# A second home for the router's slots, token numbers and scales, and a second semaphore for their scatters

## The chip, the cores and the metric

One core of a Trainium2 chip runs the whole program. The metric is the device time of one execution in microseconds. All times below are from one profiled execution of the kernel before, unless they are called runs. The engines are named as the trace names them: PE is the matrix engine, DVE the vector engine, ACT the scalar engine, POOL the engine that also issues indirect transfers, SP the engine that issues the plain ones.

## What is computed

A gated cross-attention block and a mixture-of-experts feed-forward block over 16 sequences of 100 tokens, 512 wide, all in float32:

```
x = x + tanh(g_xattn) * cross_attention(layernorm(x), context)     # 16 heads of 32, causal
route = sigmoid(layernorm(x) @ router_w)                           # 8 experts
e, p = argmax(route), max(route)                                   # one expert per token
x = x + tanh(g_ffn) * p * ((silu(h @ gate_w[e]) * (h @ up_w[e])) @ down_w[e]),   h = layernorm(x)
```

The experts are 512 -> 1024 -> 512. Each product of float32 matrices is made of three matmuls of split operands (a high part and a low part of each).

## The kernel before

The kernel has two stages. The **attention stage** goes through the 16 sequences in 4 chunks of 4 (chunk number `c`, sequence `i` in the chunk, 400 tokens a chunk). Behind the attention of each sequence come a projection (`project_part`, matmuls from `wo_hi`/`wo_lo`), the residual sum (`residual`, which needs a piece `xr` of the input that SP loads), a second layer norm and the router. The **expert stage** starts when all 1600 tokens have a place: tokens are gathered by expert in units of 216, and SP streams the experts' weights into `staging` from the last chunk on.

The order of the work on each engine is written out by hand, a call per line; engines wait for each other by semaphores alone. An engine works its calls off in that order, so a call that waits holds all behind it.

For chunks 0 to 2 (`whole`) the router's work on DVE is `choose` (10 steps: sigmoid, maximum, winner, and in step 7 the token's scale, in step 8 its number) and `place` (6 steps: rank of the token in its expert, hence a slot number). It leaves three small tiles: `scale`, `tok_i` and `slot_i`. POOL then issues four scatters (`scatter_row`: token numbers into a table in DRAM, at the rows that `slot_i` names) and some calls later one store of the scales (`store_scale`). All of these read the small tiles when they run, so the tiles may not be written again before they have landed. One set of the three tiles serves chunks 0, 1 and 2, and a second one chunk 3, whose first three sequences and last one are routed apart (`last_parts`). All scatters and stores count on one semaphore, `tok_scattered`; step 7 of `choose` for chunk `c` waits until it has counted everything of the chunks before.

For chunk 2 there is a special tail. Its scales are stored by SP (L451) and not by POOL; SP first waits for its four scatters, and at L450 loads the slots of the first unit (`idx_now`). With these POOL gathers that unit's tokens of the first three chunks early (`gather_early`, L532), so that the expert stage can start soon after chunk 3's last token is known. On POOL's list stand, in this order: chunk 2's scatters, `root_rows` for chunk 3's first three sequences (L519), a clearing of the target, `gather_early`, `root_rows` for chunk 3's last sequence (L519), chunk 3's scatters.

On DVE, around step 7 for chunk 2:

```
settled(choose, 2, whole, 6)
inverse(3, 14)
settled(choose, 2, whole, 7)
settled(choose, 2, whole, 8)
inverse(3, 15)
settled(choose, 2, whole, 9)
settled(place, 2, whole, 0)
low_output(3, 2)
```

`low_output(3, 2)` makes the low part `ao_lo` that the projection of sequence 2 of chunk 3 waits for on PE.

Of the kernel before, what the change touches and what calls it, by code (L numbers as in the profile page):

```python
# [21 lines left out]
F32 = mybir.dt.float32  # L22
# [45 lines left out]
def flamingo_block(nc, x, ctx, g_xattn, g_ffn, Wq, Wkv, Wout, router_w, gate_w, up_w, down_w, out):  # L68
# [41 lines left out]
    with st:  # L110
# [132 lines left out]
        class Part:  # L243


            def __init__(self, number, first, stop, bank):
                self.number, self.first, self.stop, self.count = number, first, stop, stop - first
                self.batches = slice(first, stop)
                self.scale, self.slot_i, self.tok_i = (b[stop - first < CB] for b in (scales, slots, toks))
# [8 lines left out]
                self.rank = self.rank_from[first].rearrange("p (i e) -> p i e", e=E)  # L258

# [67 lines left out]
        tok_scattered = Signal(sem("tok_scattered"), 16 * (CB + 1), 16 * 3)  # L327
# [42 lines left out]
        def _(sp):  # L370
# [78 lines left out]
            sp.wait_ge(tok_scattered.sem, tok_scattered.after(NCH - 2, 16 * CB))  # L449
            sp.dma_start(idx_now[0:TR], token_table[0:CAP, :].rearrange("(p t) o -> p (t o)", p=TR)).then_inc(early_loaded, 16)  # L450
            sp.dma_start(x1_rows[bass.ds((NCH - 2) * CT, CT), H:XW].rearrange("(i s) d -> s i d", s=S), whole.scale[0:S]  # L451
# [19 lines left out]
        def _(pool):  # L471
# [64 lines left out]
            def scatter_row(part, i):  # L536
                nc.gpsimd.indirect_dma_start(token_table, bass.IndirectOffsetOnAxis(ap=part.slot_i[0:S, i:i + 1], axis=0),
                                             part.tok_i[0:S, i:i + 1], None).then_inc(tok_scattered.sem, 16)

            def scatter_tokens(c, part):  # L540

                if c == 0:
                    pool.wait_ge(tok_scattered.sem, tok_scattered.after(0, 0))
                pool.wait_ge(slots_done.sem, slots_done.after(c, part.number + 1))
                pool.sem_inc(wait_passed, 1)
                for i in range(part.first, part.stop):
                    scatter_row(part, i)

            def scatter_token(c, part, i):
# [3 lines left out]
                scatter_row(part, i)  # L553

            def store_scale(c, part):
                nc.gpsimd.dma_start(x1_rows[bass.ds(c * CT, CT), H:XW].rearrange("(i s) d -> s i d", s=S), part.scale[0:S]
                                    ).then_inc(tok_scattered.sem, 16)
# [85 lines left out]
            nc.gpsimd.dma_start(token_table.rearrange("(p n) o -> p (n o)", p=P), empty[:]).then_inc(tok_scattered.sem, 16)  # L643
            nc.gpsimd.dma_start(unit_table[0:E, :], first_rows[:]).then_inc(tok_scattered.sem, 16)
# [1968 lines left out]
```

## Time and profile before

| what | value |
|---|---|
| runs of the kernel | 491.4, 493.29, 493.5 us; median 493.29 |
| time of the profiled execution | 491.52 us |
| its span in the profile | 489.8 us (1.72 us lie around it) |
| mean granted clock of PE | 0.99 |
| first matmul of the expert stage | 228.15 us from the span's start |

In a timeline each row gives the start, the duration, the engine, the source line, the operation, what it writes and reads, and in square brackets the time for which the engine had been idle before it and what ended that. In a stretch's row a granted clock of 1.00 is 2.4 GHz on PE and 0.50 is 1.2 GHz.

### The profile page before, as it was taken

How to read it: one execution, taken by the hardware profiler on the slowest of the kernel's cores; microseconds unless marked ns; L12 is line 12 of the kernel's file. 1: busy time of each engine (PE TensorE's matmuls, PEld its weight loads, DVE VectorE, ACT ScalarE, POOL GpSimd, SP SyncE). 2: the span in 40 equal slices, each digit the busy share in tenths (PEclk: the TensorE clock that was granted, in tenths of full speed). 3: DMA queues.
4: the chain of work that ended last, by engine and by line, in shares of the span. 5: the costliest groups of instructions: out<-in, count | busy, mean ns of one | idle time of the engine just before them, and what ended most of it. 6: DMA issues, size and time to landing. Idle time of an engine off the chain costs nothing.

```text
span 489.8 us, 11483 instructions
## 1 busy us (share of the span) xinstructions
PE 462.4 (94%) x3921; PEld 393.6 (80%) x3921; DVE 361.6 (74%) x707; ACT 308.8 (63%) x877; POOL 181.4 (37%) x220
## 2 busy tenths in 40 slices
PE   6987999999999989698999999999999999999994
PEld 6866888877788757487888888989888988889893
DVE  3767586767856887376778878788787877887873
ACT  1668767877767777153666656666665756666660
POOL 7157224743376376443423213322141222321121
PEclk9999999999999999799999999999999999999998
DMA  8620301320042039526667777868877797777651
GB/s 230 192 70 18 83 5 36 102 86 19 25 126 56 5 111 207 148 58 156 174 204 251 222 251 198 267 208 262 245 225 218 223 288 224 246 223 252 187 184 33
DMA packets 60184, 77.37 MB, mean 158 GB/s; under 512 B 6450, under 2 KB 41872, under 8 KB 60144
## 3 DMA queue, kind: packets, MB, share of 16 engines
q1 hardware_dynamic: 54320, 66.92, 46.1%
q0 software_dynamic: 5824, 9.93, 7.1%
q8 instruction: 23, 0.38, 0.3%
q14 instruction: 17, 0.14, 0.1%
HBM read 67.49 MB, written 10.21 MB: 159 GB/s over the span
## 4 chain that ended last, share of the span: by engine, by line
PE 64%; DVE 11%; ACT 9%; DMA 8%; issue 5%; SPq 1%; POOL 1%; DVEq 0%; ACTq 0%; POOLq 0%
PE bank L1880 10%; PE bank L1881 9%; PE bank L1882 9%; PE gate_banks L2135 7%; PE up_banks L2135 7%; ACT pr L844 4%; DMA staging<-in_L_ffn_up_w 3%; PE gate_banks L2137 3%; PE bank L1989 3%; PE up_banks L2137 3%; PE gate_banks L1976 2%; PE bank L1999 2%; DVE wq_lo L1127 2%; DMA x_rows<-scale 2%; DMA staging<-in_L_xattn_Wq 2%
## 5 line engine op out<-in xcount | busy, mean ns | idle before, releaser
L1127 DVE TENSOR_TENSOR gu_lo<-staging,gu_hi 128x1024 fp32r<-128x1024 f32 x64 | 78.2, 1223 | 17.1 <-ACT gu_hi L797 17.0
L502 POOL TENSOR_TENSOR pn<-pr,inv 100x400 f32<-100x400 f32 x64 | 54.4, 854 | 81.1 <-DVE inv L1378 76.7
L2135 PE MATMUL gate_banks<-x_hl,gu_hi 128*128 128x432 f32 x256 | 81.6, 373 | 0.7 <-DVE x_hl L1127 0.7
L2135 PE MATMUL up_banks<-x_hl,gu_hi 128*128 128x432 f32 x256 | 81.2, 372 | 0.0
L797 ACT ACTIVATE gu_hi<-staging 128x1024 fp32r<-128x1024 f32 x64 | 67.4, 1054 | 7.9 <-DMA staging<-in_L_ffn_gate_w 7.1
L2137 PE MATMUL gate_banks<-x_hl,gu_lo 128*128 128x216 f32 x256 | 67.3, 263 | 0.0
L2137 PE MATMUL up_banks<-x_hl,gu_lo 128*128 128x216 f32 x256 | 67.2, 262 | 0.0
L797 ACT ACTIVATE wkv_hi<-qT 128x432 fp32r<-128x432 f32 x32 | 18.1, 566 | 69.2 <-DVE qT L1436 69.2
L2135 PEld LDWEIGHTS gate_banks<-x_hl,gu_hi 128*128 128x128 f32 x256 | 48.1, 188 | 5.2 <-issue 0.9
L1880 PE MATMUL bank<-wq_hi,wkv_hi 128*108 128x512 f32 x128 | 51.1, 399 | 1.2 <-DVE wkv_lo L1127 0.7
L1882 PE MATMUL bank<-wq_hi,wkv_lo 128*108 128x512 f32 x128 | 50.4, 393 | 0.0
L1881 PE MATMUL bank<-wq_lo,wkv_hi 128*108 128x512 f32 x128 | 50.3, 393 | 0.0
L2135 PEld LDWEIGHTS up_banks<-x_hl,gu_hi 128*128 128x128 f32 x256 | 48.1, 188 | 2.5
L2137 PEld LDWEIGHTS gate_banks<-x_hl,gu_lo 128*128 128x128 f32 x256 | 48.9, 191 | 0.9
L2137 PEld LDWEIGHTS up_banks<-x_hl,gu_lo 128*128 128x128 f32 x256 | 48.9, 191 | 0.0
L844 ACT ACTIVATE pr<-gate_banks,nmx 100x100 f32<-100x100 f32 x128 | 42.1, 359 | 5.0 <-DVE nmx L1372 4.4
L1127 DVE TENSOR_TENSOR wq_lo<-staging,wq_hi 128x1024 fp32r<-128x1024 f32 x32 | 39.1, 1223 | 8.2 <-ACT wq_hi L797 8.2
L844 ACT ACTIVATE pr<-up_banks,nmx 100x100 f32<-100x100 f32 x128 | 42.5, 368 | 1.5 <-POOL pn L502 0.8
L1383 DVE COPY pT<-bank 100x400 f32<-100x400 f32 x64 | 35.0, 564 | 5.9 <-PE bank L1989 5.2
L1127 DVE TENSOR_TENSOR wkv_lo<-qT,wkv_hi 128x432 fp32r<-128x432 f32 x32 | 19.5, 609 | 20.2 <-ACT wkv_hi L797 20.2
L593 POOL DMA_INDIRECT out_x<-xn,idx_now x16 | 16.6, 1038 | 47.4 <-DVE xn L1452 31.1
L797 ACT ACTIVATE wq_hi<-staging 128x1024 fp32r<-128x1024 f32 x32 | 33.5, 1045 | 0.0
(298 smaller groups left out, 1107.7 us busy)
## 6 DMA issues: line engine op xcount, KB each, us to landing
staging<-in_L_ffn_gate_w SPq DMA_DIRECT2D x32, 512.0 KB, 5.9
staging<-in_L_ffn_up_w SPq DMA_DIRECT2D x32, 512.0 KB, 7.2
staging<-in_L_ffn_down_w SPq DMA_DIRECT2D x32, 512.0 KB, 4.3
x_rows<-x SPq DMA_DIRECT2D x8, 800.0 KB
xr<-in_x SPq DMA_DIRECT2D x16, 200.0 KB
xt<-in_x SPq DMA_DIRECT2D x3, 768.0 KB
staging<-in_L_xattn_Wq SPq DMA_DIRECT2D x1, 1024.0 KB, 8.4
x<-in_L_xattn_Wout SPq DMA_DIRECT2D x1, 1024.0 KB, 11.3
```

The costliest lines, as they stand in the source:

```text
L502: nc.gpsimd.tensor_tensor(pn[0:S, (c * NT + n) % DEEP], pr[0:S, n % 2], inv[0:S, n % HP].unsqueeze(2).to_broadcast([S, HP, S]), ALU.mult). ...
L593: nc.gpsimd.indirect_dma_start(of, bass.IndirectOffsetOnAxis(ap=idx_now[0:TR, t:t + 1], axis=0), rows[0:TR, t, :], None, bounds_check=T - ...
L797: return nc.scalar.activation(dst, src, ACT.Copy)
L844: ins = nc.scalar.activation(pr[0:S, n % 2, h, :], score_b[n % HP][0:S, h * S:(h + 1) * S], ACT.Exp, bias=nmx[0:S, n % HP, h:h + 1], accum ...
L1127: return nc.vector.tensor_tensor(dst, src, hi.bitcast(F32), ALU.subtract)
L1383: nc.vector.tensor_copy(pT[0:S, n % KEEP], turn_b[n % 2][0:S, 0:KC * S].rearrange("p (h s) -> p h s", h=KC)).then_inc(pT_copied.sem, 1)
L1880: nc.tensor.matmul(dst, a[0], b[0], start=first, stop=False)
L1881: nc.tensor.matmul(dst, a[0], b[1], start=False, stop=False)
L1882: return nc.tensor.matmul(dst, a[1], b[0], start=False, stop=last)
L1989: ins = nc.tensor.transpose(turn_b[n % 2][0:S, h * S:(h + 1) * S], pn[0:S, (c * NT + n) % DEEP, h, :], ident[0:S, 0:S])
L2135: nc.tensor.matmul(pair[:, m, 0:2 * CAP], gu_hi[:, s, w, k, r], x_hl[:, :, k, 0:CAP], start=k == 0, stop=False, skip_group_check=True)
L2137: ins = nc.tensor.matmul(pair[:, m, 0:CAP], gu_lo[:, s, w, k, r], x_hi[:, k, 0:CAP], start=False, stop=k == KC - 1, skip_group_check=True)
```

## The change

Chunks 0 to 2 get two sets of the three small tiles, set 0 for even chunks and set 1 for odd ones; chunk 3's parts keep a set of their own, now number 2. `Part.scale`, `Part.slot_i` and `Part.tok_i` become functions of the chunk. The one semaphore becomes three: `tables_filled` for the three transfers that fill the tables at the start, and `tok_scattered[0]` and `tok_scattered[1]` for the scatters and scale stores of even and of odd chunks. Step 7 of `choose` waits from chunk 2 on only, for the chunk two before. What SP and POOL wait for later is the same as before, told by two semaphores in place of one.

```diff
-        scales = [sb(f"scale{i}", [P, CB, XW - H], F32) for i in range(2)]
-        slots = [sb(f"slot{i}", [P, CB], I32) for i in range(2)]
-        toks = [sb(f"tok{i}", [P, CB], I32) for i in range(2)]
+        scales = [sb(f"scale{i}", [P, CB, XW - H], F32) for i in range(3)]
+        slots = [sb(f"slot{i}", [P, CB], I32) for i in range(3)]
+        toks = [sb(f"tok{i}", [P, CB], I32) for i in range(3)]
...
-                self.scale, self.slot_i, self.tok_i = (b[stop - first < CB] for b in (scales, slots, toks))
+                self.homes = (0, 1) if self.count == CB else (2, 2)
...
+            def scale(self, c):
+                return scales[self.homes[c % 2]]
...
-        tok_scattered = Signal(sem("tok_scattered"), 16 * (CB + 1), 16 * 3)
+        tables_filled = sem("tables_filled")
+        tok_scattered = [Signal(sem(f"tok_scattered{i}"), 16 * (CB + 1)) for i in range(2)]
...
-            sp.wait_ge(tok_scattered.sem, tok_scattered.after(NCH - 2, 16 * CB))
+            sp.wait_ge(tok_scattered[1].sem, tok_scattered[1].after(1, 0))
+            sp.wait_ge(tok_scattered[0].sem, tok_scattered[0].after(1, 16 * CB))
...
-                    pool.wait_ge(tok_scattered.sem, tok_scattered.after(0, 0))
+                    pool.wait_ge(tables_filled, 48)
...
-            pool.wait_ge(tok_scattered.sem, tok_scattered.after(NCH, -32))
+            pool.wait_ge(tok_scattered[0].sem, tok_scattered[0].after(1, 16 * CB))
+            pool.wait_ge(tok_scattered[1].sem, tok_scattered[1].after(1, 16 * CB))
...
-            pool.wait_ge(tok_scattered.sem, tok_scattered.after(NCH, -16))
+            pool.wait_ge(tok_scattered[1].sem, tok_scattered[1].after(2, 0))
...
-                    if part is whole:
-                        dve.wait_ge(tok_scattered.sem, tok_scattered.after(c, 0))
-                    add(nc.vector.tensor_scalar(part.scale[0:S, b], prob[0:S, b].unsqueeze(2).to_broadcast([S, n, XW - H]),
+                    if part is whole and c >= 2:
+                        dve.wait_ge(tok_scattered[c % 2].sem, tok_scattered[c % 2].after(c // 2, 0))
+                    add(nc.vector.tensor_scalar(part.scale(c)[0:S, b], prob[0:S, b].unsqueeze(2).to_broadcast([S, n, XW - H]),
```

No instruction moves on any engine; the counts on PE, DVE and SP stay 1437, 487 and 87 rows. What differs is what some rows wait for (line numbers grow by 10 to 12). On DVE, around step 7 of `choose` for chunk 2 (the row that writes `scale`), before:

```order
L1226 TENSOR_TENSOR hot<-cand,best 100x32 [waits dve_chain]
L1378 RECIPROCAL inv<-tot 100x4 [waits probs,exp_done]
L1232 TENSOR_SCALAR scale<-prob,tanh_f 100x32 [waits tok_scattered,dve_chain]
L1235 CAST tok<-tok_f 100x4 [waits dve_chain]
L1378 RECIPROCAL inv<-tot 100x4 [waits probs,exp_done]
L1237 TENSOR_SCALAR tok_f<-tok_f 100x4 [waits dve_chain]
L1245 TENSOR_TENSOR pos<-bank,next_slot 100x32 [waits rank_ready,dve_chain]
L1127 TENSOR_TENSOR ao_lo<-bank,ao_hi 128x400 [waits ao_hi_done]
```

and the same place of the kernel with the change:

```order
L1238 TENSOR_TENSOR hot<-cand,best 100x32 [waits dve_chain]
L1390 RECIPROCAL inv<-tot 100x4 [waits probs,exp_done]
L1244 TENSOR_SCALAR scale<-prob,tanh_f 100x32 [waits tok_scattered0,dve_chain]
L1247 CAST tok<-tok_f 100x4 [waits dve_chain]
L1390 RECIPROCAL inv<-tot 100x4 [waits probs,exp_done]
L1249 TENSOR_SCALAR tok_f<-tok_f 100x4 [waits dve_chain]
L1257 TENSOR_TENSOR pos<-bank,next_slot 100x32 [waits rank_ready,dve_chain]
L1139 TENSOR_TENSOR ao_lo<-bank,ao_hi 128x400 [waits ao_hi_done]
```

The order is the same; the row that writes `scale` waits for the even chunks' semaphore, that is for chunk 0's transfers, where it waited for chunk 1's.

On SP, at the load of the first unit's slots (`idx_now`), before:

```order
L396 DMA xr<-in_x 100x512 [waits x1_done]
L433 DMA staging<-in_L_ffn_up_w 128x4x256 [waits w_lo1,s_ready]
L433 DMA staging<-in_L_ffn_down_w 128x2x512 [waits w_lo2]
L396 DMA xr<-in_x 100x512 [waits x1_done]
L450 DMA idx_now<-token_table 108x2 [waits tok_scattered]
L451 DMA x_rows<-scale 100x4x8
```

and with the change:

```order
L406 DMA xr<-in_x 100x512 [waits x1_done]
L443 DMA staging<-in_L_ffn_up_w 128x4x256 [waits w_lo1,s_ready]
L443 DMA staging<-in_L_ffn_down_w 128x2x512 [waits w_lo2]
L406 DMA xr<-in_x 100x512 [waits x1_done]
L461 DMA idx_now<-token_table 108x2 [waits tok_scattered0,tok_scattered1]
L462 DMA x_rows<-scale 100x4x8
```

Here one wait has become two, at the same place.

## Rows read from the trace of the kernel before

**Rows 1.** The page: the span, and the chain that ended last, by line.

```profile
span 489.8 us, 11483 instructions
...
PE bank L1880 10%; PE bank L1881 9%; PE bank L1882 9%; PE gate_banks L2135 7%; PE up_banks L2135 7%; ACT pr L844 4%; DMA staging<-in_L_ffn_up_w 3%; PE gate_banks L2137 3%; PE bank L1989 3%; PE up_banks L2137 3%; PE gate_banks L1976 2%; PE bank L1999 2%; DVE wq_lo L1127 2%; DMA x_rows<-scale 2%; DMA staging<-in_L_xattn_Wq 2%
```

**Rows 2.** The chain that ended last, 186 to 262: start, duration, what.

```profile
191.86 8.71 DMA x_rows<-scale
```

**Rows 3.** All instructions that write or read the scale tiles.

```profile
L1232 DVE TENSOR_SCALAR scale<-prob,tanh_f x5: 228/231/241, 124.7 to 223.0; 100x32 f32<-100x32 f32 x3, 100x24 f32<-100x24 f32 x1, 100x8 f32<-100x8 f32 x1
...
its engine sat idle before it (us, times) until:
  DMA x_rows<-scale: 4.9, 1
```

**Rows 4.** Timeline of DVE around step 7 for chunk 2.

```profile
195.54 0.19 DVE L1226 TENSOR_TENSOR hot<-cand,best 100x32 bf16<-100x32 f32 x1
...
200.67 0.24 DVE L1232 TENSOR_SCALAR scale<-prob,tanh_f 100x32 f32<-100x32 f32 x1 [4.85 <-DMA x_rows<-scale]
...
201.46 0.56 DVE L1127 TENSOR_TENSOR ao_lo<-bank,ao_hi 128x400 fp32r<-128x400 f32 x1
...
207.32 0.75 DVE L1187 SCALAR_TENSOR_TENSOR x<-bank,tanh_x,xr 100x512 f32<-100x512 f32 x1 [2.42 <-PE bank L1882]
207.99 1.04 DVE L1383 COPY pT<-bank 100x400 f32<-100x400 f32 x2
```

**Rows 5.** Timeline of ACT: the high part that `ao_lo` is made from.

```profile
195.99 0.52 ACT L797 ACTIVATE ao_hi<-bank 128x400 fp32r<-128x400 f32 x1
```

**Rows 6.** Timeline of PE: two projections, the wait, and the experts' first matmul.

```profile
188.71 0.45 PE L1880 MATMUL bank<-wo_hi,ao_hi 128*100 128x512 f32 x1
...
191.33 0.40 PE L1882 MATMUL bank<-wo_hi,ao_lo 128*100 128x512 f32 x1
...
196.95 0.51 PE L2066 MATMUL gate_banks<-ident,x 100*128 100x100 f32 x4
202.08 0.75 PE L1880 MATMUL bank<-wo_hi,ao_hi 128*100 128x512 f32 x1 [4.62 <-DVE ao_lo L1127]
...
209.46 0.89 PE L1999 MATMUL bank<-pT,v 100*32 100x100 f32 x32
...
228.15 0.46 PE L2135 MATMUL gate_banks<-x_hl,gu_hi 128*128 128x432 f32 x1 [0.42 <-DVE x_hl L1127]
```

**Rows 7.** Busy time by stretch: length, PE, PEld, DVE, ACT, POOL, clock, DMA share, GB/s.

```profile
198.00:201.00 3.00, 0.00 (x0) 0.00 (x0) 0.30 (x2) 0.00 (x0) 0.00 (x0) 0.84 0.88 241
201.00:204.00 3.00, 1.92 (x5) 1.35 (x6) 2.42 (x11) 0.00 (x0) 1.27 (x2) 0.50 0.36 125
204.00:207.00 3.00, 3.00 (x9) 2.00 (x8) 0.90 (x2) 0.00 (x0) 2.39 (x3) 0.52 0.07 7
```

**Rows 8.** SP's timeline (xr), and landings of the weight loads issued just before and after it.

```profile
188.54 0.64 SPq L396 DMA_DIRECT2D xr<-in_x  x1
...
staging<-in_L_ffn_gate_w SPq DMA_DIRECT2D x1, 512.0 KB, 12.6
...
staging<-in_L_ffn_up_w SPq DMA_DIRECT2D x1, 512.0 KB, 13.4
```

**Rows 9.** POOL's timeline: chunk 2's first and last scatter, second early gather, last sequence's root.

```profile
203.59 1.06 POOL L537 DMA_INDIRECT token_table<-tok,slot  x1 [1.46 <-DVEq L1253]
...
207.52 0.98 POOL L537 DMA_INDIRECT token_table<-tok,slot  x1 [0.30 <-issue]
...
215.19 1.08 POOL L532 DMA_INDIRECT xn<-x_rows,idx_now  x1 [0.30 <-issue]
218.90 1.66 POOL L519 TENSOR_TENSOR norm_rstd<-norm_var,minus_half 100x1 f32<-100x1 f32 x1 [2.63 <-DVEq L1318]
```

**Rows 10.** Landings of one scatter each, issued at 187.28 and at 207.52.

```profile
token_table<-tok,slot POOLq DMA_INDIRECT x1, 8.0
...
token_table<-tok,slot POOLq DMA_INDIRECT x1, 2.6
```

**Rows 11.** SP's timeline: the load of the first unit's slots.

```profile
210.13 0.32 SPq L450 DMA_DIRECT2D idx_now<-token_table  x1
```

More of the change, by code:

```diff
@@ L258, in __init__, with slot_i, tok_i @@
                 self.rank = self.rank_from[first].rearrange("p (i e) -> p i e", e=E)
+            def scale(self, c):
+                return scales[self.homes[c % 2]]
+            def slot_i(self, c):
+                return slots[self.homes[c % 2]]
+            def tok_i(self, c):
+                return toks[self.homes[c % 2]]
         whole = Part(0, 0, CB, misc_b)
@@ L448, in _ @@
             load_residual(NCH - 1, 3)
-            sp.wait_ge(tok_scattered.sem, tok_scattered.after(NCH - 2, 16 * CB))
+            sp.wait_ge(tok_scattered[1].sem, tok_scattered[1].after(1, 0))
+            sp.wait_ge(tok_scattered[0].sem, tok_scattered[0].after(1, 16 * CB))
             sp.dma_start(idx_now[0:TR], token_table[0:CAP, :].rearrange("(p t) o -> p (t o)", p=TR)).then_inc(early_loaded, 16)
-            sp.dma_start(x1_rows[bass.ds((NCH - 2) * CT, CT), H:XW].rearrange("(i s) d -> s i d", s=S), whole.scale[0:S]
+            sp.dma_start(x1_rows[bass.ds((NCH - 2) * CT, CT), H:XW].rearrange("(i s) d -> s i d", s=S), whole.scale(NCH - 2)[0:S]
                          ).then_inc(scale_stored, 16)
@@ L546, in scatter_tokens @@
                 for i in range(part.first, part.stop):
-                    scatter_row(part, i)
+                    scatter_row(c, part, i)
             def scatter_token(c, part, i):
@@ L552, in scatter_token @@
                     pool.sem_inc(wait_passed, 1)
-                scatter_row(part, i)
+                scatter_row(c, part, i)
             def store_scale(c, part):
-                nc.gpsimd.dma_start(x1_rows[bass.ds(c * CT, CT), H:XW].rearrange("(i s) d -> s i d", s=S), part.scale[0:S]
-                                    ).then_inc(tok_scattered.sem, 16)
+                nc.gpsimd.dma_start(x1_rows[bass.ds(c * CT, CT), H:XW].rearrange("(i s) d -> s i d", s=S), part.scale(c)[0:S]
+                                    ).then_inc(tok_scattered[c % 2].sem, 16)
             def gather_tokens(u):
@@ L642, in _ @@
             pool.wait_ge(consts, CONSTS)
-            nc.gpsimd.dma_start(token_table.rearrange("(p n) o -> p (n o)", p=P), empty[:]).then_inc(tok_scattered.sem, 16)
-            nc.gpsimd.dma_start(unit_table[0:E, :], first_rows[:]).then_inc(tok_scattered.sem, 16)
-            nc.gpsimd.dma_start(unit_table[E:UNITS_MAX, :], first_rows[0:UNITS_MAX - E, :]).then_inc(tok_scattered.sem, 16)
+            nc.gpsimd.dma_start(token_table.rearrange("(p n) o -> p (n o)", p=P), empty[:]).then_inc(tables_filled, 16)
+            nc.gpsimd.dma_start(unit_table[0:E, :], first_rows[:]).then_inc(tables_filled, 16)
+            nc.gpsimd.dma_start(unit_table[E:UNITS_MAX, :], first_rows[0:UNITS_MAX - E, :]).then_inc(tables_filled, 16)
             root_first(0)
@@ L1285, in choose_rows @@
                 if part.number == 0:
-                    chain.add(nc.vector.tensor_copy(toks[1][0:S], tok_f[0:S]))
+                    chain.add(nc.vector.tensor_copy(toks[2][0:S], tok_f[0:S]))
                 for k in range(7):
```

10 lines of the change are left out of this document (5 added, 5 removed).

## The prediction

> **What bounds the kernel now.** I read the chain that ended last first. It runs mostly through PE, but its list of lines holds one transfer that does no arithmetic for anybody: the store of 400 tokens' scales, `x_rows<-scale`, with 2% of 489.8 us [rows 1]. In order of time that is one piece, 8.71 us from its issue on POOL at 191.86 to its landing at 200.57 [rows 2]. So the end of the kernel hangs, at that place, on a store that nothing reads for a long time.
>
> Next, who waits for it. The view of the scale tiles says that DVE idled before writing them once, 4.9 us, for that store, though it wrote them five times: for chunks 0 and 1 the wait costs nothing now [rows 3]. DVE's timeline has the place: `hot` at 195.54, then 4.85 us idle, then `scale` at 200.67. That is step 7 of `choose` for chunk 2, which waits until chunk 1's scales, in the same tile, have landed [rows 4]. Behind it on DVE's list stands `ao_lo` for sequence 2 of chunk 3, at 201.46, and PE stops for that: 4.62 us before its projection at 202.08 [rows 4, 6]. PE does nothing at all from 198 to 201 [rows 7]. What follows until the experts' first matmul at 228.15 is a chain of short steps between PE, DVE, ACT and POOL. So the stall is on the path, and what it is worth is read here and not from the busy shares.
>
> **The wait that goes.** With a tile of its own, chunk 2 waits for chunk 0's scatters and store. Those had landed when DVE wrote chunk 1's scales, since that write had to wait for them and did not idle [rows 3]; so for chunk 2 this wait is over long before. `scale` then starts 4.85 us earlier, at 195.82, and `ao_lo` at 196.61 and ends at 197.17 [rows 4]. What hid behind the stall is ready by then, but barely: ACT's `ao_hi` ends at 195.99 + 0.52 = 196.51, 0.1 us ahead [rows 5]. PE has its last transposes from 196.95 to 197.46 [rows 6], so the projection follows with no gap: 197.23 instead of 202.08. **First term: 4.85 us.**
>
> **The clock that stays up.** The projection is 12 matmuls. After the stall it takes from 202.08 to the residual's start at 207.32, 5.24 us; one sequence earlier, the same 12 took from 188.71 to 191.33 + 0.40, 3.02 us [rows 4, 6]. The granted clock says why: 0.84 between 198 and 201, then 0.50 and 0.52 until 207 [rows 7], so PE ran at 1.2 GHz, having been idle since 197.5. Without the idle stretch nothing in these rows brings the clock down. **Second term: 5.24 - 3.02 = 2.2 us**, with 0 as its lower end, in case the clock falls anyway (then the projection ends at 202.5, the third term below is gone as well, and the gain is 4.85). The Trainium skill speaks of this (TensorE: Matmul & The Clock Gate, section "What's actually happening"): the slow clock is the engine's default, and only recent activity of PE lifts it. By that rule too the term is 2.2, and without the rule, taking the loss as bad luck of this one execution, it is 0.
>
> Together the projection would end 7.07 us earlier, at 207.32 - 7.07 = 200.25.
>
> **What is late next.** The residual needs `xr`, a piece of the input. SP issued it at 188.54, in the middle of weight loads; the load issued just before it took 12.6 us to land and the one just after it 13.4 [rows 8]. At these it lands between 201.1 and 201.9. Before, nobody noticed, since the residual came at 207.32. Now it waits: start at 201.5, the middle, a shift of only 5.8 us. Behind the residual on DVE stand two copies of turned probabilities, until 207.99 + 1.04 = 209.03, which PE's next weighting at 209.46 needs [rows 4, 6]. There is 0.43 us of slack, so the weighting moves by 5.8 + 0.43 = 6.2 us. With `xr` at 201.1 it is 6.65, at 201.9 it is 5.85, and if it lands earlier than its neighbours, by 200.25, the full 7.07. **Third term: -0.85 us, between 0 and -1.2.**
>
> **What else the change adds.** Two waits in place of one on SP (before `idx_now`, where SP stood waiting until 210.13 anyway [rows 11]) and on POOL: no instruction, and the second condition is fulfilled before the first. The wait for the filled tables and the missing waits of chunks 0 and 1 change nothing, as those never stalled [rows 3]. The larger tiles move all tiles allocated later by the same 192 bytes a partition; I take 0, and come back to it below.
>
> **What must follow the shift.** Chunk 2's four scatters on POOL move by DVE's 4.85 us: the first from 203.59 to 198.7, the last from 207.52 to 202.7 [rows 9]. They now go out while the weight loads still fill the transfer engines: share 0.88 between 198 and 201, 0.36 until 204, 0.07 after that [rows 7]. A scatter took 8.0 us under that load and 2.6 us without it [rows 10]. SP's `idx_now` follows the last landing (207.52 + 2.6 = 210.1, [rows 9 to 11]), and the second early gather ends 6.14 us after that (215.19 + 1.08 - 210.13). POOL must be free again for the last sequence's root, at 218.90 - 6.2 = 212.7 [rows 9]. That allows the last scatter 3.9 us. Issued at 202.7 it meets the share of 0.36 for about a microsecond and then 0.07; so I take 3 us, near the unloaded price: `idx_now` at 205.7, gathers done at 211.8, 0.9 us in hand. **Fourth term: 0**, and at worst (8.0 us: 210.7, then 216.8) -4.1.
>
> Everything later, down to 228.15 and through the experts, is released by instructions that have moved; the transfer engines are nearly empty from 204 on [rows 7], and so the experts' stage of 489.8 - 228.15 = 261.6 us should move as a block.
>
> **The sum.** 4.85 + 2.2 - 0.85 + 0 = 6.2 us. The profiled execution took 491.52 us, so its like would take 485.3. Of the three runs one lies by it (491.4) and two at 493.3 and 493.5; nothing in the profile says what those two spent. From the median, 493.29, the sum gives 487.1. I predict the middle, **486.2 us**. What can be told from no change in this kernel is about 0.5%, 2.5 us, so 6.2 us should be seen.
>
> **Rivals.**
>
> *Part of the gain is eaten on POOL* (0.17). The scatters land late, the early gathers hold POOL, and the root of the last sequence waits behind them. For it: 8.0 us is what a scatter took in this load, and the hand is 0.9 us. Against it: the load ends at about the time of the last scatter [rows 7]. The gain is between 6.2 - 4.1 = 2.1 and 5 us: 486.5 to 489.4 from the profiled execution, up to 491.2 from the median. The Trainium skill leans this way (DMA: Bandwidth & Descriptors, section "Issuing engines are not separate DMA queues"): transfers share the same 16 engines whoever issued them. The rows of 8.0 and 2.6 us agree, but cannot say which of them a scatter at 202.7 will get.
>
> *The experts' start is set by something that does not move* (0.07). The chain also holds weight loads (`staging<-in_L_ffn_up_w`, 3%, [rows 1]); if their stream sets the pace from the start, the 6.2 us come back as a wait for weights, and the time is that of before, 491.5 to 493.3. Against it: the loads wait for buffers that compute frees, and after 204 the transfer engines idle [rows 7].
>
> *Slower* (0.05). The tiles that moved hold the experts' split weights. If a matmul, a copy or a load ran slower from the new addresses, it would do so for 261.6 us: 1% costs 2.6 us, and above 6.2 / 261.6 = 2.4% the kernel is slower than before; at 4% it takes 485.3 + 10.5 = 495.8. Nothing in the rows shows such a dependence.
>
> **Chances and range.** The forecast, a gain of 5 to 7.1 us, has 0.71: 484.4 to 486.5 from the profiled execution and 486.2 to 488.3 from the median. The first rival has 0.17, the second 0.07, the third 0.05. Faster by over 0.5%: 0.71 and all but 0.02 of the first rival, 0.86. Within 0.5%: 0.07 + 0.02 = 0.09. Slower: 0.05. For 8 in 10 the range takes the forecast's whole spread and about half of the first rival: from 483.9 (7.1 off the lowest run, 491.4, and 0.4 for its scatter) to 489.6.
>
> **What would show it.** In the profile after: no idle time of DVE before `scale` for chunk 2; PE going from its transposes at 197.5 straight into the projection, at a granted clock of 1.00 from 195 to 210; a new idle time of DVE before the residual of sequence 2, about 1.2 us, ended by the transfer of `xr`; `idx_now` between 205 and 206.5; the last sequence's root waiting for DVE and not for POOL's gathers; the experts' first matmul at about 222, and 261.6 us from there to the end. I am wrong if `ao_lo` starts before 197 and the experts still start later than 224 (something between is not tied to the shift), if the clock falls without the stall, or if the stretch from the experts' first matmul to the end grows by more than a microsecond.

## The result, and the profile after

The changed kernel was measured against the kernel before on three occasions, each time on one chip for both. The comparisons leave disturbed runs out; the medians are over all runs.

| occasion | changed, median | before, median | ratio, 95% interval |
|---|---|---|---|
| first | 490.62 us (21 runs) | 492.21 us (21 runs) | 0.9943 [0.9921, 0.9965] |
| second | 490.53 us (12 runs) | 491.88 us (32 runs) | 0.9960 [0.9930, 0.9989] |
| third | 489.83 us (12 runs) | 492.32 us (23 runs) | 0.9939 [0.9904, 0.9975] |

So it is faster, by 2.0 to 3.0 us (0.4 to 0.6%). I had forecast 6.2 us and 486.2 us, with a range up to 489.6: **the direction was right, the size was not**, and the time lies outside the range.

The page of the changed kernel (first occasion, this execution took 487.73 us): the span, and the chain that ended last, by line.

```profile
span 486.1 us, 11483 instructions
...
PE bank L1892 10%; PE bank L1893 9%; PE bank L1894 9%; PE gate_banks L2147 7%; PE up_banks L2147 6%; ACT pr L856 4%; DMA staging<-in_L_ffn_up_w 4%; PE bank L2001 4%; PE gate_banks L2149 3%; PE up_banks L2149 3%; PE gate_banks L1988 2%; DMA xt<-in_x 2%; ACT gu_hi L809 2%; PE bank L2011 2%; DVE wq_lo L1139 2%
```

The store `x_rows<-scale`, which had 2% in [rows 1], is off the chain. DVE's timeline from step 6 of `choose` for chunk 2 on (start, duration, what; idle time ahead and its releaser in brackets), which answers to [rows 4]:

```profile
196.08 0.19 DVE L1238 TENSOR_TENSOR hot<-cand,best 100x32 bf16<-100x32 f32 x1
...
196.28 0.23 DVE L1244 TENSOR_SCALAR scale<-prob,tanh_f 100x32 f32<-100x32 f32 x1
196.54 0.78 DVE L1247 CAST tok<-tok_f 100x4 int32<-100x4 f32 x1
...
197.66 0.56 DVE L1139 TENSOR_TENSOR ao_lo<-bank,ao_hi 128x400 fp32r<-128x400 f32 x1
...
201.34 0.75 DVE L1199 SCALAR_TENSOR_TENSOR x<-bank,tanh_x,xr 100x512 f32<-100x512 f32 x1 [0.43 <-PE bank L1894]
202.01 1.05 DVE L1395 COPY pT<-bank 100x400 f32<-100x400 f32 x2
```

The 4.85 us ahead of `scale` are gone. Two smaller things are new: everything stands 0.54 us later than before at `hot` (196.08 for 195.54; a pause of PE some microseconds earlier that the profile names "issue"), and the cast of the token numbers takes 0.78 us. It runs beside a product on POOL; POOL's timeline, with the answers to [rows 9]:

```profile
196.44 0.85 POOL L513 TENSOR_TENSOR pn<-pr,inv 100x400 f32<-100x400 f32 x1 [1.86 <-DVE inv L1390]
...
199.79 1.07 POOL L548 DMA_INDIRECT token_table<-tok,slot  x1 [1.46 <-DVEq L1265]
...
203.73 0.98 POOL L548 DMA_INDIRECT token_table<-tok,slot  x1 [0.31 <-issue]
...
211.55 1.08 POOL L543 DMA_INDIRECT xn<-x_rows,idx_now  x1 [0.30 <-issue]
214.44 1.66 POOL L530 TENSOR_TENSOR norm_rstd<-norm_var,minus_half 100x1 f32<-100x1 f32 x1 [1.80 <-DVEq L1330]
```

The last scatter is issued at 203.73 and the second early gather ends at 212.63. The last root then waits another 1.80 us for DVE, so the gathers delay nobody. SP's timeline has the landing of that scatter, as in [rows 11], and the two loads of `xr`:

```profile
187.68 1.30 SPq L406 DMA_DIRECT2D xr<-in_x  x1
...
193.09 0.31 SPq L406 DMA_DIRECT2D xr<-in_x  x1
207.30 0.32 SPq L461 DMA_DIRECT2D idx_now<-token_table  x1
```

PE's timeline, which answers to [rows 6]:

```profile
198.28 0.48 PE L1892 MATMUL bank<-wo_hi,ao_hi 128*100 128x512 f32 x1 [0.28 <-DVE ao_lo L1139]
...
203.49 0.89 PE L2011 MATMUL bank<-pT,v 100*32 100x100 f32 x32
204.31 1.58 PE L2091 MATMUL gate_banks<-router_c,x2T 128*100 128x8 f32 x16
205.74 0.46 PE L1892 MATMUL bank<-wo_hi,ao_hi 128*100 128x512 f32 x1
...
210.14 0.18 PE L2052 MATMUL gate_banks<-hot,before 100*100 100x24 bf16 x1
...
223.68 0.47 PE L2147 MATMUL gate_banks<-x_hl,gu_hi 128*128 128x432 f32 x1 [0.42 <-DVE x_hl L1139]
```

And the stretches (length, busy time of PE, PEld, DVE, ACT, POOL, granted clock, DMA share, GB/s), against [rows 7]:

```profile
198.00:201.00 3.00, 2.72 (x12) 1.98 (x13) 2.55 (x8) 0.51 (x1) 1.40 (x2) 1.00 0.73 207
201.00:204.00 3.00, 2.94 (x50) 2.65 (x52) 2.55 (x7) 0.91 (x2) 2.23 (x3) 1.00 0.26 88
204.00:207.00 3.00, 3.00 (x40) 2.52 (x29) 1.52 (x9) 1.19 (x5) 2.52 (x3) 0.87 0.07 6
207.00:210.00 3.00, 3.00 (x9) 1.97 (x9) 1.41 (x8) 1.22 (x2) 0.00 (x0) 0.56 0.09 5
```

The projection of sequence 2 now runs at a clock of 1.00, from 198.28 to the residual at 201.34: 3.06 us instead of 5.24. But the clock falls anyway, 5 us behind it. The projection of sequence 3 takes 4.40 us (205.74 to 210.14), where it took 2.84 before (211.72 to 214.56).

So in this pair of profiles: 4.85 (stall) - 0.54 (later `hot`) - 0.51 (`ao_lo` 1.58 us behind `hot`; 1.07 without the stall in [rows 4]) + 2.18 (projection of sequence 2) = 5.98, and the weighting came 209.46 - 203.49 = 5.97 us earlier. The half clock of the next projection takes back 1.56; the experts start 4.47 earlier. From there to the end it is 262.44 us for 261.67, and 3.7 us of the span remain.

This execution is a quick one for its kernel: 487.73 us, where the median of its occasion is 490.62. Two later profiles of the same kernel (486.85 and 486.31 us) lie as far under theirs, 3.7 and 3.5 us; the kernel before was profiled 0.7 us under its own (491.52 for 492.21). So the profiles show gains of 3.8 to 5.2 us where the runs show 2.0 to 3.0, and what the slower executions of the changed kernel spend stands in no profile.

### The profile page after: what moved, and what is told of

It is laid out like the page before. It is cut to its first block, busy times and chain, and to the rows that moved or that the text cites. A ratio compares the mean times of both kernels' runs of the same rounds, so it can differ in the third digit from the quotient of the medians.

```text
span 486.1 us, 11483 instructions
## 1 busy us (share of the span) xinstructions
PE 463.8 (95%) x3921; PEld 394.1 (81%) x3921; DVE 362.0 (74%) x707; ACT 309.1 (64%) x877; POOL 183.2 (38%) x220
## 4 chain that ended last, share of the span: by engine, by line
PE 60%; DVE 13%; ACT 9%; DMA 7%; issue 6%; POOL 2%; SPq 1%; DVEq 0%; ACTq 0%; POOLq 0%
PE bank L1892 10%; PE bank L1893 9%; PE bank L1894 9%; PE gate_banks L2147 7%; PE up_banks L2147 6%; ACT pr L856 4%; DMA staging<-in_L_ffn_up_w 4%; PE bank L2001 4%; PE gate_banks L2149 3%; PE up_banks L2149 3%; PE gate_banks L1988 2%; DMA xt<-in_x 2%; ACT gu_hi L809 2%; PE bank L2011 2%; DVE wq_lo L1139 2%
## 5 line engine op out<-in xcount | busy, mean ns | idle before, releaser
L1894 PE MATMUL bank<-wq_hi,wkv_lo 128*108 128x512 f32 x128 | 50.4, 394 | 0.0
```

Of the source, the lines that this page charges most:

```text
L1894: return nc.tensor.matmul(dst, a[1], b[0], start=False, stop=last)
```

## The experiments

Theory **A**, formed on this profile: the stall's 4.85 us are gained, and what is missing is the clock, which falls a few microseconds later instead, plus the slow cast. Rival **B**: the new addresses (every tile behind the small ones moved by 192 bytes) cost time. Rival **C**: the clock term is worth its 2.2 us in time, and something else is missing. The second occasion added a suspect, the late rows of `xr`.

**The wait put back** into the changed kernel, addresses and semaphores as changed:

```diff
                     if part is whole and c >= 2:
+                        dve.wait_ge(tok_scattered[1].sem, tok_scattered[1].after(1, 0))
                         dve.wait_ge(tok_scattered[c % 2].sem, tok_scattered[c % 2].after(c // 2, 0))
```

> The changed kernel with the removed wait put back: step 7 of chunk 2 waits for chunk 1's transfers as well, homes and semaphores stay. Theory A (the stall on chunk 1's store was the whole difference; part of what it gives is taken back by PE's clock, which falls a few us later in a stretch of light PE work): DVE idles 4 to 5 us before chunk 2's scale again, PE 4 to 5 us before the projection, and the time is that of the kernel before, ratio 0.998 to 1.002. Rival B (the new addresses of the tiles cost time in the experts' stage): the stage from the experts' first matmul to the end is longer than the 261.65 us of before by 0.7 us or more, and the ratio to before is 1.0015 to 1.004.

Measured 493.28 us against 491.28, ratio 1.0033 [1.0000, 1.0065]. DVE's timeline:

```profile
201.15 0.24 DVE L1245 TENSOR_SCALAR scale<-prob,tanh_f 100x32 f32<-100x32 f32 x1 [5.21 <-DMA x_rows<-scale]
```

The whole gain is gone with the wait: the wait is its cause. The 1.0033 left B open, so the addresses were tried alone.

**The addresses alone**: the kernel before, with three of each small tile, two of them used.

```diff
-        scales = [sb(f"scale{i}", [P, CB, XW - H], F32) for i in range(2)]
+        scales = [sb(f"scale{i}", [P, CB, XW - H], F32) for i in range(3)]
```

(and `slots` and `toks` in the same way)

> The kernel before with nothing of the change but its addresses: three tiles each of scales, slots and token numbers are allocated and two are used, so every tile allocated behind them lies 192 bytes further in its partition, as in the changed kernel. No instruction, order or wait is changed. Rival B (the new addresses cost time, which would explain why the changed kernel with the old wait put back took 1.0033 of the time before): a ratio of 1.002 to 1.004. Theory A (the missing time lies in the clock and in the cast beside GpSimd; addresses cost nothing): 0.998 to 1.002. By both, VectorE waits about 5 us ahead of the scale of chunk 2 for the store, as before.

Ratio 0.9997 [0.9972, 1.0022]. **B falls**: addresses cost nothing that can be measured. Whether anything but noise made the 1.0033 isn't shown.

**Half the stall**: the kernel before, with chunk 1's store issued right behind its scatters.

```diff
+            store_scale(1, whole)
...
-            store_scale(1, whole)
```

> The kernel before (one home, one semaphore) with chunk 1's scale store issued right behind its scatters, three scale_probs earlier on POOL, at about 188.3 instead of 191.9. Theory A: the store lands about 3.5 us earlier, near 197, DVE idles 1 to 1.5 us instead of 4.85, PE's clock does not fall to half in that projection, and the experts start 3 to 5 us earlier than 228.15; ratio 0.993 to 0.997. Rival D (in most runs the stall is short, and the profiled run of before was an unlucky one): no difference, ratio 0.999 to 1.001.

POOL issued the store at 188.01 instead of 191.86, and DVE's wait shrank from 4.85 to 2.13 us:

```profile
198.24 0.24 DVE L1232 TENSOR_SCALAR scale<-prob,tanh_f 100x32 f32<-100x32 f32 x1 [2.13 <-DMA x_rows<-scale]
```

Ratio 0.9959 [0.9928, 0.9991], about 2.0 us for 2.7 us less of stall. So rival D of that expectation, that the stall is short in most runs, falls. The gain is as much as the full change's, although 2.1 us of stall remain, which A does not explain by itself: it would give the full change 2 us more. One difference is that the residual came at 204.27 here, 3 us behind the landing of its rows (201.13); the late rows, below, cost this kernel nothing.

**The clock alone, in the kernel before**: 24 spare matmuls (400 columns, into a bank that is free, results unused) on PE's list ahead of the projection of sequence 2, so that PE works through the stall.

```diff
+            fill(24)
             project_part(3, 2, 0)
```

> The kernel before, with 24 spare matmuls of 400 columns (0.17 us each, 4.0 us in all) in the 4.6 us in which PE waits for ao_lo: the stall stays, only PE's clock is kept up through it. Theory A: the projection of sequence 2 takes 3.0 us where it took 5.2, but the clock falls later, in the light stretch between 208 and 213, in this profile or in part of the runs; the gain over before is 0 to 1 us. Rival C (the clock term is real and whole, 2.2 us): clock 1.00 from 195 to 222, the experts start 2.2 us earlier than 228.15, ratio about 0.9955.

The stretches:

```profile
198.00:201.00 3.00, 3.00 (x19) 3.00 (x18) 0.00 (x0) 0.00 (x0) 0.00 (x0) 1.00 0.91 258
201.00:204.00 3.00, 2.13 (x11) 1.46 (x10) 2.11 (x11) 0.00 (x0) 0.85 (x1) 1.00 0.41 133
204.00:207.00 3.00, 3.00 (x26) 2.48 (x24) 2.75 (x6) 0.22 (x1) 2.20 (x3) 1.00 0.03 8
```

The clock stayed at 1.00 and the projection took 3.07 us (202.68 to the residual at 205.75). The experts' first matmul came 25.28 us behind `scale` (201.27 to 226.55), for 27.48 before: 2.2 us less, as C had it. Yet the ratio is 1.0014 [0.9986, 1.0042]; 2.2 us would be 0.9955. **C falls**, for the time: what the clock loses at this one place isn't worth 2.2 us in the runs, and where they lose it again isn't shown. One reserve: the spare matmuls ended 0.87 us ahead of the projection; in an execution whose stall is shorter by more than that, they would hold it up themselves.

**The clock alone, in the changed kernel**: two spare matmuls each ahead of four steps of PE between the projections of sequences 2 and 3.

```diff
             turn_row(3, 1)
+            fill(2)
             route_row(3, 0)
+            fill(2)
...
             route_row(3, 1)
+            fill(2)
             route_row(3, 2)
+            fill(2)
```

> The changed kernel with 8 spare matmuls of 400 columns (0.17 us each, 1.3 us in all) between the transposes and 8-column router matmuls of chunk 3's first sequences. Theory A (the clock falls since PE's work there is light): the clock stays at 1.00 from 195 to 213, the projection of sequence 3 takes 3.0 us where it took 4.4, and the time is that of the changed kernel within 0.5 us (1.3 paid, 1.4 to 1.6 back), ratio to before about 0.994. If the clock falls there all the same, 1.3 us slower than the changed kernel, ratio about 0.997.

```profile
204.00:207.00 3.00, 3.00 (x53) 2.81 (x42) 1.60 (x9) 1.23 (x5) 2.01 (x3) 1.00 0.08 22
207.00:210.00 3.00, 3.00 (x19) 2.17 (x17) 1.70 (x9) 0.79 (x3) 0.41 (x2) 1.00 0.09 5
```

The clock holds at 1.00 (0.87 and 0.56 in the profile above), and the projection of sequence 3 takes 2.8 us. The ratio is 0.9913 [0.9873, 0.9953]: A's 0.994 lies inside, the 0.997 of a clock that falls all the same does not, and the interval overlaps the changed kernel's.

**The changed kernel again**, nothing edited:

> The changed kernel once more, with nothing edited, beside the three others on one chip. Theory A: a ratio inside 0.992 to 0.9965 again, VectorE without a wait ahead of the scale of chunk 2, the cast of 0.78 us beside GpSimd again if GpSimd's product begins within 0.2 us of it, and a low clock somewhere between 195 and 222 us again in the profile, since the light work of the routers of the last chunk is the same. If the profile shows the clock at 1.00 throughout there and the experts' first matmul at 222 us, the fall in the first profile was a chance and the forecast sum of 6.2 us stands for such runs. Rival B gives nothing else here.

The time is in the table above. This profile differs from the first at two places. The clock was 1.00 throughout from 195 to 222, with the projection of sequence 3 in 2.86 us: its fall is not there in every execution. In this one nearly the whole forecast shift arrives at the experts:

```profile
223.13 0.47 PE L2147 MATMUL gate_banks<-x_hl,gu_hi 128*128 128x432 f32 x1 [0.42 <-DVE x_hl L1139]
```

That is 26.77 us behind `hot` (196.36), for 32.61 before: 5.84 us less. And DVE waited ahead of the residual of sequence 2:

```profile
202.56 0.75 DVE L1199 SCALAR_TENSOR_TENSOR x<-bank,tanh_x,xr 100x512 f32<-100x512 f32 x1 [1.38 <-PE bank L1894]
```

The view names PE, but the last matmul L1894 had ended at 201.19 + 0.40 = 201.59, which is 0.97 us earlier. The trace's semaphore events put the landing of `xr` at 202.48, 0.08 us ahead of the residual. So this is the wait for `xr` that I had forecast; in the first profile `xr` had landed at 200.51 and the residual waited for PE.

**The cast taken away from POOL's product**: steps 8 and 9 of `choose` for chunk 2, with the wait, moved ahead of the copies of turned probabilities.

```diff
             inverse(3, 13)
+            settled(choose, 2, whole, 8)
+            settled(choose, 2, whole, 9)
             keep_turned(3, 10)
...
-            settled(choose, 2, whole, 8)
             inverse(3, 15)
-            settled(choose, 2, whole, 9)
```

> The changed kernel with steps 8 and 9 of the choice of chunk 2 (the cast of the token numbers and their step by 400) taken from behind the scale to the stretch ahead of the copies of turned probabilities (VectorE waited 0.47 us there in the changed kernel's profile), the wait for the scatters of chunk 0 with them. Theory A: the cast takes 0.17 us there, as it does wherever no GpSimd operation runs beside it; the low part of the attention output of sequence 2 begins 0.7 to 1.0 us sooner after hot than the 1.58 us of the changed kernel's profile (196.08 to 197.66), but the projection gains only the 0.28 us that it waited for it, since TensorE's transposes ended at 198.00. So 0.3 us less at the weighting, and a time 0 to 0.5 us under the changed kernel's. Rival (the cast is slow for a reason of its own, such as the first write to the third home): it takes about 0.8 us at the new place too.

```profile
193.02 0.26 DVE L1247 CAST tok<-tok_f 100x4 int32<-100x4 f32 x1
...
197.10 0.56 DVE L1139 TENSOR_TENSOR ao_lo<-bank,ao_hi 128x400 fp32r<-128x400 f32 x1
197.58 0.74 DVE L1259 TENSOR_TENSOR pos<-pos,hot 100x32 f32<-100x32 f32 x1
```

The cast is short there, so its 0.78 us came from what ran beside it, and `ao_lo` follows `hot` (196.04) after 1.06 us instead of 1.58. Now `pos` meets POOL's next product and takes 0.74 us instead of 0.23; that one is behind `ao_lo`. PE's projection follows at once:

```profile
197.73 0.47 PE L1892 MATMUL bank<-wo_hi,ao_hi 128*100 128x512 f32 x1
```

It begins 1.69 us behind `hot`, for 2.20 in the changed kernel's profile: the whole 0.5 us of the cast, and not only the 0.28 us that I had expected. The experts start at 221.82, the earliest of all profiles. Still the ratio is 0.9940 [0.9909, 0.9970], no more than the changed kernel's; in this profile the experts' stage is longer instead, 264.88 us for 261.67 before.

**The early cast and the spare matmuls together:**

> The changed kernel with both: the cast at its early place and the eight spare matmuls (2 ahead of each of four stretches of TensorE) that held the clock at 1.00 through the projection of sequence 3. Theory A: no low clock between 195 and 222 us, projection of sequence 3 in 2.8 us, the experts' first matmul at 22.5 to 23.2 us after the point 200 (222.5 to 223.2 us of the span), a ratio of 0.988 to 0.993. Rival C (the clock of that stretch has nothing to do with the time that is missing): the ratio of the changed kernel, 0.994.

Ratio 0.9937 [0.9904, 0.9971], the clock at 1.00 from 195 to 222, the experts at 222.35. Up to the experts the profile did what A said, and the time didn't move. `xr` landed at 200.86 and the residual came at 200.94. Here too the experts' stage grew, to 265.35 us: of the 5.8 us by which it starts earlier than in the kernel before, 2.1 are left in the span. The page's chain by line has more of the weight loads than before (7% and 4%, where [rows 1] has 3% for `ffn_up_w`):

```profile
span 487.7 us, 11499 instructions
...
PE bank L1892 8%; PE bank L1893 7%; PE bank L1894 7%; DMA staging<-in_L_ffn_up_w 7%; PE gate_banks L2152 4%; DMA staging<-in_L_ffn_gate_w 4%; PE up_banks L2152 4%; ACT pr L856 4%; PE bank L2001 4%; DVE wq_lo L1139 3%; ACT gu_hi L809 3%; ACT wq_hi L809 2%; PE gate_banks L1988 2%; PE bank L2011 2%; PE gate_banks L2154 2%
```

**The rows of `xr` loaded early**, for sequence 2 of the last chunk, into a tile of their own, ahead of the experts' first weights on SP's list:

```diff
                 for i in range(2):
                     load_residual(c + 1, i)
+                if c == NCH - 2:
+                    sp.dma_start(xr_late[0:S], xf[bass.ds((NCH - 1) * CT + 2 * S, S), :]).then_inc(xr_late_loaded, 16)
...
-            load_residual(NCH - 1, 2)
```

(the residual of that sequence waits for `xr_late_loaded` and reads `xr_late`)

> The changed kernel, with the rows that the residual of sequence 2 of the last chunk adds loaded into a home of their own, issued ahead of the experts' first weights instead of behind them. Theory A (what the removed stall leaves behind is, in most executions, a wait for these rows: in the profiles of the changed kernel's second look, of the spare matmuls and of the early cast the residual began 0.07 to 0.08 us behind their landing, 0.4 to 1.0 us after the projection's end): the residual of sequence 2 waits 0.45 us or less, for TensorE, and the weighting begins 7.0 to 7.2 us after hot instead of 7.97 us (204.33 less 196.36) in the second look; the time falls by 0.4 to 1.0 us under the changed kernel's, a ratio of 0.991 to 0.995. Rival (the rows' landing is hidden in the median run, as in the changed kernel's first profile, where they landed at 200.51 and the residual began at 201.34): the changed kernel's ratio, 0.994 to 0.996.

487.30 us against 492.47, ratio 0.9877 [0.9825, 0.9929]: more than either theory said. The residual began at 200.12, 0.43 us of wait, for PE, as A had it; the weighting came 7.40 us behind `hot` and not 7.0 to 7.2.

> The changed kernel with both the early rows and the early cast of the token numbers. Theory A: both waits that took the place of the stall are gone: the weighting begins 6.7 to 6.9 us after hot, and the time is 0.8 to 1.4 us under the changed kernel's, a ratio of 0.990 to 0.994. If it stays at 0.994 or above, the time that the profile frees ahead of the weighting is lost again behind it, and the clock is what is left.

With the early cast as well: 0.9914 [0.9882, 0.9946]. The weighting came 7.31 us behind `hot` (196.32 to 203.63), with a half clock from 205.9 to 209.3; the cast again adds nothing.

> The kernel of the early rows and the early cast with the eight spare matmuls in the routers' stretch as well. Theory A: as that kernel in the profile up to the weighting (plus 0.45 us for two spare matmuls ahead of it), no low clock between 195 and 222 us, and a mean clock over the runs above that of the kernel without spare matmuls; a ratio of 0.989 to 0.993. The rival that spare matmuls only take the time that the clock gives back: the same ratio as without them, within 0.001.

With cast and spare matmuls: 0.9895 [0.9841, 0.9949]; indistinguishable from the two others.

> The kernel before with the early rows alone. There the rows landed at 201.25 and the residual began at 207.32, so their landing is covered by 6 us: every theory gives a ratio of 0.998 to 1.002, VectorE's wait of 4.8 to 5.5 us ahead of the scale unchanged. If it is faster by more, the early load helps somewhere else (the weights behind it, for one), and the gain of the kernels with it is not the residual's.

In the kernel before, the early rows give 1.0004 [0.9969, 1.0039]: under the stall they are worth nothing that can be measured.

**The same wait shortened and lengthened, beside the changed kernel on one chip.** Longer means the load of `xr` put behind two more loads of weights:

```diff
-            load_residual(NCH - 1, 2)
             sp.wait_ge(s_ready.sem, s_ready.after(NCH, 0))
             for w in range(1, 3):
                 load_weights(0, 0, 1, w)
+            load_residual(NCH - 1, 2)
```

> The changed kernel with nothing edited, beside the two other kernels of this look on one chip, so that they can be set against it directly. A ratio of 0.992 to 0.997, as twice before.

> The changed kernel with the early rows once more, now beside the changed kernel itself. Theory A1 (the rows' late landing is what most runs of the changed kernel wait for in place of the stall, 1.0 us and more in the median run): 0.3 to 0.6 per cent under the changed kernel of the same chip, a ratio of 0.988 to 0.992. Theory A2 (the 0.9877 of the first look was chance of five runs; the rows are worth the 0 to 1.0 us that the profiles show): 0 to 0.2 per cent under it, a ratio of 0.992 to 0.996.

> The changed kernel with the same load of the rows put behind two more transfers of weights, so that it lands about 1.5 us later (203.5 to 204.5 us of the span instead of 200.5 to 202.5), with the same instructions otherwise: the suspected wait made longer. Both theories that hold the rows to be on the path: the residual of sequence 2 begins at their landing, 1.5 to 3 us later than in the changed kernel, and the time rises by as much, a ratio of 0.998 to 1.001. If the rows' landing weren't on the path behind the removed stall, the changed kernel's ratio.

| kernel | median | ratio, 95% interval | mean clock of the runs |
|---|---|---|---|
| rows early | 487.18 us | 0.9877 [0.9820, 0.9935] | 0.994 |
| changed kernel | 489.83 us | 0.9939 [0.9904, 0.9975] | 0.989 |
| rows later | 492.98 us | 1.0010 [0.9979, 1.0041] | 0.986 |

DVE's residual of sequence 2 in the three, in the order of the table:

```profile
201.87 0.75 DVE L1206 SCALAR_TENSOR_TENSOR x<-bank,tanh_x,xr_late 100x512 f32<-100x512 f32 x1 [0.45 <-PE bank L1901]
```

```profile
201.94 0.75 DVE L1199 SCALAR_TENSOR_TENSOR x<-bank,tanh_x,xr 100x512 f32<-100x512 f32 x1 [1.49 <-issue]
```

```profile
204.58 0.75 DVE L1199 SCALAR_TENSOR_TENSOR x<-bank,tanh_x,xr 100x512 f32<-100x512 f32 x1 [3.45 <-issue]
```

The first begins 0.04 us behind PE's last matmul. The second begins 0.08 us behind the landing of `xr` (201.86) and 1.09 behind PE's last matmul (200.85); the third 0.08 behind the landing (204.50) and 3.05 behind the matmul (201.53). In the third PE then idles and its clock goes down; PE's timeline and the stretches of that kernel:

```profile
205.39 0.56 PE L2078 MATMUL gate_banks<-ident,x 100*128 100x100 f32 x4 [2.19 <-DVE x L1199]
206.35 1.56 PE L2011 MATMUL bank<-pT,v 100*32 100x100 f32 x32 [0.40 <-DVE pT L1395]
```

```profile
204.00:207.00 3.00, 1.21 (x20) 1.02 (x24) 2.31 (x4) 0.50 (x1) 0.94 (x1) 0.85 0.13 17
207.00:210.00 3.00, 3.00 (x37) 2.71 (x30) 2.18 (x8) 0.50 (x1) 1.80 (x2) 0.50 0.09 5
210.00:213.00 3.00, 3.00 (x11) 2.28 (x11) 1.33 (x8) 0.58 (x3) 1.80 (x2) 0.50 0.09 14
```

A residual 2 to 3 us later takes the whole gain away (the intervals of the changed kernel and of the late rows don't meet). So a later landing of `xr` is not hidden behind the removed stall. Only part of that is the wait itself: against the second profile of the table the weighting comes 1.96 us later behind `hot` (10.04 for 8.08), and the experts 4.94 (33.23 for 28.29); the rest comes in the stretch in which the clock is down. What the landing costs as it stands in the changed kernel, this does not tell. From the side of the shorter wait the ratio fell to 0.9877 twice, near what A1 had (0.988 to 0.992), but the interval overlaps the changed kernel's.

Two more profiles of the kernel with early rows, to see where its clock came back:

> The kernel of the early rows, one more profile of it. Its ten runs of two looks had a mean clock of 0.994, and the two that were profiled 0.989 and 0.992. Theory A1 (the early rows keep TensorE's clock up in the routers' stretch in most runs): at least one of this profile and the next shows no low clock between 195 and 222 us, and the experts' first matmul 25.5 to 27 us after hot (27.7 and 29.4 us in the two profiles that there are, 26.8 to 28.3 us in the three of the changed kernel). Theory A2 (the clock that the runs gained lies elsewhere): both show a low stretch there, as the first two did.

> The same kernel and the same expectation as the look ahead of it; two are taken, since the clock falls in some executions and not in others.

The first showed 1.00 throughout from 195 to 222 and the experts 26.08 us behind `hot` (197.60 to 223.68); the second a fall from 207.6 to 211.0 and 27.20 us. By the letter that is A1 of this expectation (the early rows keep the clock up), but the four profiles of this kernel show the fall three times, so the profiles don't show that early rows keep the clock up. As single runs they took 489.83 and 490.69 us beside 492.93 for the kernel before, gains of 3.1 and 2.2 us and not 6. What the early rows add to the change lies between nothing and 3 us.

## Why the prediction missed

**First term, the stall (4.85 us): right.** DVE no longer waits ahead of `scale`, the projection starts 3.80 us earlier (202.08 to 198.28; 4.85 less the later `hot` and the slower cast), and putting the wait back takes the gain back.

**Second term, the clock (2.2 us): this is the step that failed**, in the sentence "Without the idle stretch nothing in these rows brings the clock down". The loss at the stall is real and recurs: with the full stall the projection took 5.24, 4.46, 4.79 and 5.49 us (the kernel before, the wait put back, the addresses alone, the early rows in the kernel before), and without it 3.06. What failed is that the clock then stays up. It falls behind the projection in two of three profiles of the changed kernel, at a cost of 1.56 us in the first and 1.31 in the third; a clock that falls without the stall was one of my signs of being wrong. I take the light work there (transposes, the 8-column matmuls of the router) for the cause: of the nine profiles without the stall, the later rows or spare matmuls six show the fall, of the three with spare matmuls (and without the stall) none. Apart from the spare matmuls nothing tested that cause. The clock also falls where the change doesn't reach: in the first profile of the changed kernel it was 0.83 from 30 to 40 us, in the second 0.83 from 10 to 20. Over all runs that were compared, the mean granted clock is 0.9876 before (105 runs) and 0.9887 after (42 runs). At half speed in the rest, (1 - clock) x 2 x span is about 12.1 us at the low level before and 11.0 after: one microsecond less, where the forecast had removed a stretch of almost 7. The spare matmuls in the kernel before say the same by themselves: clock up in the profile, time 1.0014. I priced what leaves this one place and not what the clock loses elsewhere; the lower end that I gave, 0, was the one to take.

**Third term, the late rows (-0.85 us): the mechanism was right.** In two of three profiles the residual begins 0.08 us behind the landing of `xr`, 0.97 and 1.09 us after PE's last matmul; in the first profile it doesn't wait for it. At the weighting, where I had put the term, that is 0.56 and 0.67 us (7.97 and 8.08 us behind `hot`, for 7.41 in the first): smaller than my -0.85, inside my bounds of 0 to -1.2.

**Fourth term, the gathers on POOL (0): right**, with less exactness than I wrote. `idx_now` went out at 207.30 and not between 205 and 206.5, since the last scatter took 3.5 us to land (203.73 to 207.23, its landing by the trace's semaphore events) and was issued a microsecond later than I had worked out. The last root still had 1.80 us in hand.

**Not foreseen: the cast of 0.78 us beside POOL's product**, 0.51 us at `ao_lo` and at the projection. The stall had kept the two apart. Taken away, it gave nothing that the time shows.

**The experts' stage** was to move as a block of 261.6 us. It took 262.44, 262.11 and 260.79 us in the three profiles of the changed kernel and 261.67 before, and the addresses alone gave 0.9997. But in four profiles it took 264.2 to 265.4 us: the early cast with and without spare matmuls, and the last two of the early rows. In these the loads of `ffn_gate_w` and `ffn_up_w` have 8 to 11% of the span in the chain that ended last, where [rows 1] has 3% for `ffn_up_w`. That looks like my second rival in part (0.07: an earlier start of the experts that comes back as a wait for weights). It is not shown: the second profile of the changed kernel has 8% as well, at 262.11 us, and no run moved the weight loads.

So the sum that the rows support, with nothing for the clock, is 4.85 - 0.6 (rows, where they are late) - 0.5 (cast) + 0 = 3.7 us. Measured were 2.0, 2.8 and 3.0 us, and 3.7 us (0.9925) lies in the intervals of the first and the third occasion and just outside the second's. The 0.7 to 1.7 us that are left I can't place. That the experts' stage takes them back is a rival that stays open.

## What to carry to other kernels

A gain from TensorE's clock belongs in a sum only with several executions behind it, and over the whole span: here the loss at one place went with its stall, and the clock fell at others. An earlier start of a stage is not yet an earlier end: set the profiled execution beside the median, and see whether the last stage keeps its length. When a stall goes, the transfers that it covered are next; here a load of 200 KB, issued behind four of 512 KB, landed about 1 us after PE had finished in two of three profiles, and it can be issued ahead of them in the same edit. A run in which the suspected wait is made longer tells whether anything hides it; what the wait costs as it stands, it doesn't tell.

## What the runs showed of the hardware

PE's granted clock fell to the low level while the profile has PE busy for all of a stretch: 0.56 from 207 to 210 with 3.00 of 3.00 us busy, behind 2.94 and 3.00 of small matmuls and transposes. In another execution of the same kernel it stayed at 1.00 there. The Trainium skill (TensorE: Matmul & The Clock Gate, section "What's actually happening") says that the throttled state is the default and that activity releases it; the rows agree on the projection that no longer follows an idle stretch, and they show that the busy time of a view does not tell by itself when the clock will fall.

A DVE operation of 0.17 us (the cast, 100 by 4) took 0.78 beside a product on POOL, and one of 0.23 (`pos`, two operands from SBUF) took 0.74 beside the next. `ao_lo`, which reads one of its operands from PSUM, took 0.56 us beside that product as well (197.66 to 198.22 in the first profile, the product from 197.47 to 198.32), and 0.57 ahead of one (187.65). The Trainium skill (SBUF — State Buffer, section "SBUF: two separate sides") says that DVE and GpSimd share a pair of ports under an exclusive lock, held for the whole instruction, which some DVE operations need. The two stretched rows end as POOL's product ends (197.32 for 197.29 in the first profile, 198.32 for 198.26 with the early cast), which agrees.
